# Third stage, 16 heads: in odd slots the transposes of the unit two ahead go in front of the product with the values

**Profile.** The page is one execution under the profiler, slowest core; times in us unless marked ns, Lnnn a source line. Parts: engine busy times, 40 slices in busy tenths (PEclk is TensorE's granted clock), DMA queues, the critical chain, the costliest instruction groups (busy, mean ns, idle before and its releaser), DMA issues.

```text
span 359.6 us, 9912 instructions
## 1 busy us (share of the span) xinstructions
PE 312.5 (87%) x3824; PEld 255.3 (71%) x3824; DVE 201.6 (56%) x428; ACT 176.5 (49%) x458; POOL 119.0 (33%) x214
## 2 busy tenths in 40 slices
PE   8899988899968999999999699999977787677671
PEld 7788877799957687787877488888855555455350
DVE  4587886445550676686768530000056777668852
ACT  2556554245532676676667451320436645446431
POOL 4400131000003412444234321011037656667644
PEclk9999998999986999999999999999999999989996
DMA  3941186013400201110100000000000011100001
GB/s 88 283 188 41 31 265 144 0 45 75 132 16 1 76 16 47 46 46 31 44 0 3 2 2 31 0 0 0 16 15 2 16 46 34 59 15 15 31 16 44
DMA packets 23730, 17.63 MB, mean 49 GB/s; under 512 B 15056, under 2 KB 21472, under 8 KB 23696
## 3 DMA queue, kind: packets, MB, share of 16 engines
q1 hardware_dynamic: 22784, 13.64, 13.1%
q0 software_dynamic: 912, 3.52, 2.9%
HBM read 8.77 MB, written 1.05 MB: 27 GB/s over the span
## 4 chain that ended last, share of the span: by engine, by line
PE 46%; issue 7%; DVE 7%; POOL 5%; ACT 3%; POOLq 0%; DVEq 0%
PE psum L1355 8%; PE psum L1340 8%; PE psum L1227 5%; PE psum L1180 5%; PE psum L1244 4%; PE psum L1200 3%; PE psum L1218 3%; PE psum L1439 2%; PE psum L1259 2%; POOL sc L1137 2%; PE psum L1193 2%; DVE rsum L1816 2%; PE psum L1391 2%; DVE sc L1797 2%; PE psum L1402 2%
## 5 line engine op out<-in xcount | busy, mean ns | idle before, releaser
L1137 POOL TENSOR_TENSOR sc<-sc,nmax 128x512 f32<-128x512 f32 x32 | 32.7, 1042 | 23.2 <-DVE nmax L1804 23.2
L1715 DVE TENSOR_REDUCE nmax<-psum 128x8 f32<-128x1024 f32 x16 | 19.6, 1225 | 23.6 <-PE psum L1218 23.6
L1797 DVE TENSOR_TENSOR sc<-psum,ff_mask 128x512 f32<-128x512 f32 x32 | 20.6, 686 | 19.6 <-PE psum L1391 18.4
L1615 ACT ACTIVATE gT<-psum,columns 128x256 f32<-128x256 f32 x32 | 13.4, 470 | 33.4 <-PE psum L1340 33.4
L1402 PE MATMUL psum<-ident,sc 128*128 128x128 f32 x128 | 20.4, 282 | 10.8 <-ACT pT L1642 8.6
L1860 DVE TENSOR_TENSOR x_tok<-psum,x_tok 128x256 f32<-128x256 f32 (+1 forms) x8 | 3.4, 425 | 45.6 <-PE psum L1355 45.6
L1545 ACT COPY pT<-psum 128x512 f32<-128x512 f32 x32 | 18.7, 585 | 20.7 <-PE psum L1227 20.6
L1340 PE MATMUL psum<-yT,mlp_w 128*128 128x256 f32 (+1 forms) x128 | 28.6, 379 | 0.0
L1355 PE MATMUL psum<-mlp_w,gT 128*128 128x256 f32 x128 | 28.6, 380 | 0.0
L1642 ACT COPY pT<-psum 128x512 f32<-128x512 f32 x32 | 18.5, 578 | 19.4 <-PE psum L1402 19.3
L1355 PEld LDWEIGHTS psum<-mlp_w,gT 128*128 128x128 f32 x128 | 24.1, 190 | 3.5 <-issue 0.4
(11 more groups left out here) (173 smaller groups left out, 753.3 us busy)
## 6 DMA issues: line engine op xcount, KB each, us to landing
mlp_w<-in_mlp_w SPq DMA_DIRECT2D x2, 1024.0 KB, 8.5
ring<-hT SPq DMA_DIRECT2D x8, 256.0 KB, 2.4
squares<-in_squares POOLq DMA_DIRECT2D x1, 1536.0 KB, 11.3
x_ring<-in_x SPq DMA_DIRECT2D x8, 128.0 KB, 2.1
c_ring<-in_ctx SPq DMA_DIRECT2D x8, 128.0 KB, 2.1
l_weights<-in_l_weights POOLq DMA_DIRECT2D x1, 1024.0 KB, 5.9
c_ring<-hT SPq DMA_DIRECT2D x8, 128.0 KB, 2.3
x_ring<-hT SPq DMA_DIRECT2D x8, 128.0 KB, 2.3
```

What stands on the lines that cost most here:

```text
L1137: nc.gpsimd.tensor_tensor(s, s, spread(nmax[:, h, p * KVH:(p + 1) * KVH], 2, S), ALU.add)\
L1715: nc.vector.reduce_max(nmax[:, h, 0:KVH].rearrange("p (r o) -> p r o", o=2), b_s2.rearrange("p r (o n) -> p r o n", o=2), AX.X, negate=Tru ...
L1797: nc.vector.tensor_tensor(sc[:, k, :, :].rearrange("p r (g n) -> p r g n", g=2), b_s3[:, :, p * P:(p + 1) * P].rearrange("p r (g n) -> p r ...
```

**Starting point.**

- time, median of 3 runs: 361.64 us (360.63 to 361.91)
- the profiled execution's own time: 361.46 us
- its span: 359.6 us
- mean granted TensorE clock: 0.968 of full speed
- TensorE busy (PE): 312.5 us, 87%
- VectorE busy (DVE): 201.6 us, 56%
- ScalarE busy (ACT): 176.5 us, 49%

**Reference program.**

```python
h = concatenate([x, latents], axis=1)
q = (latents @ q_w + q_b)                     # 16 heads of 16
kmat, v = h @ kv_w + kv_b                     # per head
attn = einsum('bkhd,bnhd->bhkn', q, kmat) / DH
attn = softmax(where(full_mask, attn, -inf))
attn_out = einsum('bhkn,bnhd->bkhd', attn, v)
attn_out = attn_out @ out_w + out_b + residual
out = rmsnorm(attn_out, postnorm_w)
out = gelu(out @ mlp_w1 + mlp_b1) @ mlp_w2 + mlp_b2
return out + residual
```

**Patch.** In odd slots of the third stage, `turn` of unit k + 2 (of this trip or the next) is issued on TensorE in front of `values`, where it stood behind it. Even slots have no `values` and keep their order. Operations, operands, semaphores, buffers and the other engines' programs stay as they are.

```diff
                         scores(i, h + 2)
                     elif k % 2 == 0 and after:
                         scores(i + 1, h + 2 - HALVES)
-                    if k % 2:
-                        values(i, h)
                     if k + 2 < UNITS:
                         turn(i, k + 2)
                     elif after:
                         turn(i + 1, k + 2 - UNITS)
+                    if k % 2:
+                        values(i, h)
                     if k == 0 and not is_first(i):
                         out_project(i - 1, 1)
                     if after and k == 1:
```

**Effect.** The edit cost 0.64% of the run time.

The kernel after takes 365.39 us in the median of 22 executions (361.80 to 367.93), the kernel before 361.79 us (360.57 to 365.75). The ratio is 1.0064, with a 95% interval of 1.0035 to 1.0094; the medians alone differ by 1.0%. The ratios in this document leave out executions that are over 1.5% above the fastest of their own kernel (3 of these 22 after); those are the ones with the most time at the low TensorE clock, so medians stand beside the ratios.

What follows compares the result with a forecast made beforehand. TensorE was taken as the limit in the stage's middle, so only its waits count: 0.9 + 0.3 - 0.8, about +0.4 us, less later absorption, +0.2 us. The forecast was 361.8 us, range 360.8 to 363.2 us.

Steps and rivals of the forecast that it cites:

- the full granted clock of the stage's middle: Middle of the third stage: TensorE itself is the limit, busy 22.69 of 22.70 us at full granted clock.
- less what later waits absorb: After the summed waits: later waits take in part of about +0.4 us, leaving +0.2 us.
- its strongest slower case: Copies 0.3 us late at all seven places, ScalarE still at an exponential, last trip's wait not swallowed: about 364.5 us; slower 0.11.
- The first trip's wait, +0.9 us: First trip's slot 0: the next instruction after a turn comes 1.42 us later, not 0.49, costing 0.9 us.
- 0 to 0.1 us of wait at each of seven output projections: Slots 0 and 4: the projection's 1.45 us just covers the 1.42 us a copy needs; 0.3 us in all.
- The last trip's second stop, swallowed: Last trip's slot 2: the same 0.9 us fall before a 1.20 us wait on VectorE, which should swallow most.
- The gain of 0.8 us at the end: End of the last trip: the last turn precedes a product that covers its copy, so a 0.77 us wait falls away.
- The sum, +0.2 us: Whole change: 0.9 + 0.3 - 0.8, about +0.4 us, less what later waits absorb, gives +0.2 us.

**Why the prediction was wrong: the waits came as forecast, the clock did not.**

**Main cause.** The measured +0.64% is TensorE's clock, not the cost of the new order. Of 34 executions with the change, 17 stand at a mean granted clock of 0.941 to 0.946 and take 366.5 to 367.9 us; 16 stand at 0.963 and take 361.8 to 363.2 us, the same as the kernel before at 0.963 (362.6 to 363.2 us). In the profiled execution TensorE ran 23.6 us at 1.2 GHz between 114 and 352.5 us, against 3.4 us before, and the time from the MLP on grew by 5.56 us in code that wasn't changed. With TensorE kept busy by products that nobody reads, the clock of the profiled executions stayed full from 114 to 361 us, and old and new order took 370.83 and 369.93 us.

**What brings the spells.** In the traces it is where the third layer's end lies after the clock's last rise before it, at about 114 us, during that layer's first projections. A delay of 1.1 us put into the first trip with the old order everywhere gave the same picture: half of its executions at 0.950 to 0.955 and 367.1 to 368.1 us, and a fall of the clock in the last trip 88.74 us after the rise, just behind a wait of 1.25 us that ended 88.40 us after it. In the kernel before that wait ends 87.29 us after the rise, and the clock stays full; in two traces with the change it ends 88.34 and 88.53 us after it, a delay of 1.05 to 1.24 us, and the clock falls 88.74 to 88.75 us after it. With the old order put back in the first trip alone, the last trip's waits are those of the whole change, but the wait of 1.25 us ends 87.41 us after the rise, and the clock does not fall there.

**The step that failed.** The prediction took the full granted clock of the stage's middle as a given, summed waits alone, and held that what follows the stage can only shrink the sum (+0.4 us, "less what later waits absorb": +0.2). That last step failed: from the MLP to the last output projection the time grew by 5.56 us in the profiled execution, since TensorE was busy 6.40 us longer for the same matmuls, at the low clock. The prediction priced no way in which a shift of 1 us changes the clock behind it; its strongest slower case, a copy that comes late at each of seven output projections, did not occur. The Trainium skill (TensorE: Matmul & The Clock Gate, "What's actually happening") says that a monitor of how busy the array has been gates its clock, between a half and the full rate, and that it does not start anew with the kernel. The trace agrees as far as it goes: all spells are at 0.50 or 1.00, and one and the same kernel shows mean clocks of 0.946 and 0.963.

**The terms of the sum, one by one.**
- The first trip's wait, +0.9 us: right. The next turn started 1.42 us after the one before it (124.29 to 125.71 us), 0.77 us of it a wait. With the old order in that one slot, and the clock held full by extra products, the stretch from the third layer's first trip to the last output projection fell by 0.76 us.
- 0 to 0.1 us of wait at each of seven output projections: none was seen, the copies came in time. Instead the order itself costs TensorE a little: an output projection follows the one before it after 11.48 us in the middle trips, against 11.34 us before (136.04 to 147.52 us after, 147.47 to 158.81 us before, neither with a wait). From the third layer's first projection to the output projection at the start of the last trip it is 85.32 us after and 84.16 us before, 1.16 us more, of which 0.77 us is the first trip's wait. The place was wrong, the size (the other 0.39 us) about right.
- The last trip's second stop, swallowed: right. The wait of 1.20 us on VectorE shrank to 0.40 us, and the next output projection started 94.06 us after the third layer's first projection, against 93.14 us before: +0.92 us, no more than it was late ahead of that stop.
- The gain of 0.8 us at the end: too small, and then lost. From the last trip's output projection to the MLP it was 5.39 us before; with the old order in the first trip's slot alone and the clock full there it was 4.20 us, a gain of 1.19. With the whole change it was 5.30, since these products ran at half clock (the output projection 1.72 us instead of 1.13).
- The sum, +0.2 us: about right for the order's own cost. With the clock held full by extra products it was +0.43 us in the traces. Without them an estimate is 0.92 us up to the last trip's output projection less the gain of 1.19 us behind it, -0.27 us up to the MLP.

**What stays open.** The change with the old order put back in the first trip, and so without that trip's wait, was expected to keep the clocks of before, and it did not: 363.22 us against 361.75, with a fall at 268.56 us in the fourth layer, within a wait of 2.04 us that now came 1.07 us sooner. That fits a shift in the other direction, but its low-clock executions (5 of 12 at 0.950 to 0.955) have no trace, and no kernel with an edit that shifts nothing was run, so it is not shown that every spell comes from a shift. The 5.56 us all arise in the fourth layer: the stretch from the MLP to that layer's first turn is 62.20 us before and after. Its spells were not taken apart one by one. Nor has any execution of the kernel after at 0.963, so what keeps the clock up in those is not shown. Why executions of one kernel fall into a few levels at all is not shown either.

**What to carry to other kernels.**

Before a small reorder is priced, mark the stretches where TensorE waits on and off at full clock, downstream of the change too, and ask whether a shift of a microsecond can bring the clock down there: here a delay of about 1 us cost 4 to 5 us in half of the executions. When a change moves the time far more than its waits can, cut both traces where the granted clock changes, and compare executions of equal clock before blaming the order. A delay put into the old kernel, and extra products that hold the clock, are two cheap ways to tell the clock from the order.

**What the runs showed of the hardware.**

- The clock fell although TensorE had no wait longer than 1.25 us in the last trip: waits of 0.77, 0.40 and 1.25 us ended 4.59, 2.53 and 0.41 us ahead of the fall at 202.59 us. With the old order put back in the first trip the same three waits ended 0.93 us sooner after the clock's last rise, and it did not fall in the third layer.
- In four traces of three kernels (the whole change twice, the change with the old last trip, the old order with a delay) the fall came 88.74 to 88.75 us after the clock's last rise, although the rise itself lay between 113.29 and 114.74 us; and times of one kernel fell into a few narrow levels, each with its own mean clock (the kernel before: 0.972 to 0.973 at 360.3 to 360.9 us, 0.963 at 362.6 to 363.2 us, 0.959 at 363.2 to 364.1 us).
- A 128x128 product in this number format is two records of about 0.115 us each, so 0.23 us (six took 1.50 us with their start and end).
